# Row transfers of four expert FFNs moved to SyncE, row multiply of two of them to VectorE, output weights prepared earlier

### Which function is being tuned?

```python
# L0 (f0): 1 shared + 8 routed experts, hidden 1024, top 2
for e in range(E):
    routed_out = routed_out + cw[:, e:e + 1] * (jax.nn.silu(flat @ w1[e]) @ w2[e])
# L1 (f1): 16 experts, hidden 256, top 4 of 2 chosen groups
    h = jax.nn.silu(x2 @ W1[e].T + b1[e]) * (x2 @ W3[e].T + b3[e])
    y = y + (h @ W2[e].T + b2[e]) * we[:, None]
# L2 (f2): 32 experts, hidden 128, top 6 of 40, where 8 experts return x itself
    gate, up = jnp.split(x @ Wgu.T, 2, axis=-1)
    out = out + we[:, None] * (jax.nn.silu(gate) * up @ Wd.T)
# L3 (f3): 8 experts, hidden 1024, top 1
```

### What was edited?

- All four FFNs: SyncE issues the store of the rows and, when it has landed, their loads, at a fixed place among the weight loads (before load 9, 10, 10 and 8 of the FFN); ScalarE no more.
- f1, f2: VectorE multiplies by the row, Pool no more; the output products come at `s - lag - 2`, with lag 7 and 13 for 6 and 11; output weights are split `lead` = 2 and 7 steps before the row is used, in 5 and 11 slots for 4; `prod` has `lag + 2` buffers.
- f1, f2: the rows are loaded in four pieces (1, 3, then the rest of the first half, then the second half) for three.
- f1, f2: 7 and 9 steps of the router run before the first unit (0 and 2 before), and the turn comes at step 3 and 4 for 4 and 6.
- f2: Pool adds the zero experts' part when the rows have landed, no longer after unit 24.

```diff
-        dn = [(u + self.lag, ...) for u in range(0, self.units, self.dn_load)]
+        dn = [(u + self.lag - self.lead, ...) for u in range(0, self.units, self.dn_load)]
...
-FFNS = [Ffn("f0", 9, 8, False, 8, 9, 2, T, 1, 0, 1, 1), Ffn("f1", 16, 2, True, 16, 16, 4, T, 3, 6, 2, 4),
-        Ffn("f2", 32, 1, True, 40, 33, 6, T, 5, 11, 4, 8), Ffn("f3", 8, 8, False, 8, 8, 1, OWN, 1, 0, 1, 1)]
+FFNS = [Ffn("f0", 9, 8, False, 8, 9, 2, T, 1, 0, 0, 1, 1, 9), Ffn("f1", 16, 2, True, 16, 16, 4, T, 3, 7, 2, 2, 4, 10),
+        Ffn("f2", 32, 1, True, 40, 33, 6, T, 5, 13, 7, 4, 8, 10), Ffn("f3", 8, 8, False, 8, 8, 1, OWN, 1, 0, 0, 1, 1, 8)]
...
-            def rows_out(self, act):
-                self.wait(act, "cwt", 1)
-                act.dma_start(self.cw_dram, self.cwt).then_inc(self.sem("rows_out"), 16)
-            def rows_in(self, act):
-                self.wait(act, "rows_out", 16)
+            def rows(self, sp):
+                self.wait(sp, "cwt", 1)
+                sp.dma_start(self.cw_dram, self.cwt).then_inc(self.sem("rows_out"), 16)
+                self.wait(sp, "rows_out", 16)
                 for i, (a, b, tile) in enumerate(self.chunks):
-                    act.dma_start(tile, ...)
+                    sp.dma_start(tile, ...)
...
-                self.wd = [... for s in range(4)]
+                self.wd = [... for s in range({"f1": 5, "f2": 11}[p])]
-                self.prod = [... for s in range(f.lag + 4)]
+                self.prod = [... for s in range(f.lag + 2)]
-                first = 2
-                self.chunks = [(0, first, ...), (first, cut, ...), (cut, f.rows, late)]
+                first, second = 1, 4
+                self.chunks = [(0, first, ...), (first, second, ...), (second, cut, ...), (cut, f.rows, late)]
...
-                return {"f1": (4, 0), "f2": (6, 0)}[self.p]
+                return {"f1": (3, 0), "f2": (4, 0)}[self.p]
...
-                    o = s - f.lag - 3
+                    o = s - f.lag - 2
...             Gated.act
-                    v, l = s - f.lag, s - f.lag - 1
+                    v, r = s - f.lag + f.lead, s - f.lag
-                        if g == 0 and 0 <= l < f.units:
-                            (high part of hid l, ahead of the activation)
+                        if 0 <= r < f.units:
+                            self.wait(act, "raws", r + 1)
+                            self.wait(act, "out", r - 2)
+                            act.copy(self.hid[r % 3][0], self.prod[r % len(self.prod)]).then_inc(self.sem("hi"), 1)
-                        if (s, g) == self.out_at:
-                            self.rows_out(act)
-                        if (s, g) == self.in_at:
-                            self.rows_in(act)
...             Gated.dve
-                if self.p == "f2":
-                    next(route)
+                for _ in range({"f1": 7, "f2": 9}[self.p]):
                     next(route)
                 for s in self.steps_range():
-                    v, l = s - f.lag, s - f.lag - 2
+                    v, r, l = s - f.lag + f.lead, s - f.lag, s - f.lag - 1
+                    if 0 <= r < f.units:
+                        row = self.weight_row(dve, r)
+                        self.wait(dve, "raw", f.groups * (r + 1))
+                        q = self.prod[r % len(self.prod)]
+                        dve.tensor_tensor(q, q, over(row, f.groups), ALU.mult).then_inc(self.sem("raws"), 1)
+                    if 0 <= l < f.units:
+                        (low part of hid l)
...             Gated.pool
-                for v in range(f.units):
-                    pool.tensor_tensor(q, q, over(cwb, f.groups), ALU.mult).then_inc(self.sem("raws"), 1)
-                    if self.p == "f2" and v == 24:
-                        (two operations for the zero experts)
+                if self.p == "f2":
+                    (the two operations)
...             Plain.act
-                        if (u, g) == (1, f.groups - 1):
-                            self.rows_out(act)
-                        if (u, g) == (2, 0):
-                            self.rows_in(act)
...
         def _(sp):
             tok_load(sp)
+            rows_at = {PLACE[f"{x.p}_up", 0] + x.f.loads_first: x for x in (f0, f1, f2, f3)}
             for k, (_, _, words) in enumerate(LOADS):
+                if k in rows_at:
+                    rows_at[k].rows(sp)
                 if k >= RING:
                     sp.wait_ge(*freed(k - RING))
```

More of the change, by code:

```diff
@@ L39, with __init__ @@
 class Ffn:
-    def __init__(self, name, units, mt, gated, experts, rows, top, width, ahead, lag, up_load, dn_load):
+    def __init__(self, name, units, mt, gated, experts, rows, top, width, ahead, lag, lead, up_load, dn_load, loads_first):
         self.name, self.units, self.mt, self.gated = name, units, mt, gated
         self.experts, self.rows, self.top, self.width = experts, rows, top, width
-        self.ahead, self.lag = ahead, lag
-        self.up_load, self.dn_load = up_load, dn_load
+        self.ahead, self.lag, self.lead = ahead, lag, lead
+        self.up_load, self.dn_load, self.loads_first = up_load, dn_load, loads_first
         mats = 2 if gated else 1
@@ L59, in loads @@
         up = [(u - self.ahead, f"{self.name}_up", u // self.up_load, self.up_load * self.up_w) for u in range(0, self.units, self.up_load)]
-        dn = [(u + self.lag, f"{self.name}_dn", u // self.dn_load, self.dn_load * self.dn_w) for u in range(0, self.units, self.dn_load)]
+        dn = [(u + self.lag - self.lead, f"{self.name}_dn", u // self.dn_load, self.dn_load * self.dn_w) for u in range(0, self.units, self.dn_load)]
         return [x[1:] for x in sorted(up + dn, key=lambda x: x[0])]
-FFNS = [Ffn("f0", 9, 8, False, 8, 9, 2, T, 1, 0, 1, 1), Ffn("f1", 16, 2, True, 16, 16, 4, T, 3, 6, 2, 4),
-        Ffn("f2", 32, 1, True, 40, 33, 6, T, 5, 11, 4, 8), Ffn("f3", 8, 8, False, 8, 8, 1, OWN, 1, 0, 1, 1)]
+FFNS = [Ffn("f0", 9, 8, False, 8, 9, 2, T, 1, 0, 0, 1, 1, 9), Ffn("f1", 16, 2, True, 16, 16, 4, T, 3, 7, 2, 2, 4, 10),
+        Ffn("f2", 32, 1, True, 40, 33, 6, T, 5, 13, 7, 4, 8, 10), Ffn("f3", 8, 8, False, 8, 8, 1, OWN, 1, 0, 0, 1, 1, 8)]
 def columns(*parts):
@@ L707, in turn @@
                 mm.then_inc(self.sem("cwps"), 1)
-            def rows_out(self, act):
-                self.wait(act, "cwt", 1)
-                act.dma_start(self.cw_dram, self.cwt).then_inc(self.sem("rows_out"), 16)
-            def rows_in(self, act):
-                self.wait(act, "rows_out", 16)
+            def rows(self, sp):
+                self.wait(sp, "cwt", 1)
+                sp.dma_start(self.cw_dram, self.cwt).then_inc(self.sem("rows_out"), 16)
+                self.wait(sp, "rows_out", 16)
                 for i, (a, b, tile) in enumerate(self.chunks):
-                    act.dma_start(tile, self.cw_dram[a:b, :].unsqueeze(0).broadcast_to([P, b - a, self.f.width])).then_inc(self.sem(f"rows{i}"), 16)
+                    sp.dma_start(tile, self.cw_dram[a:b, :].unsqueeze(0).broadcast_to([P, b - a, self.f.width])).then_inc(self.sem(f"rows{i}"), 16)
             def weight_row(self, eng, u):
@@ L927, in place @@
                 self.wu = [[al.take(f"{p}wu{s}{x}", f.up_w, dtype=fr) for x in ("hi", "lo")] for s in range(self.slots)]
-                self.wd = [[al.take(f"{p}wd{s}{x}", f.dn_w, dtype=fr) for x in ("hi", "lo")] for s in range(4)]
+                self.wd = [[al.take(f"{p}wd{s}{x}", f.dn_w, dtype=fr) for x in ("hi", "lo")] for s in range({"f1": 5, "f2": 11}[p])]
                 cut = f.rows // 2
@@ L932, in place @@
                 self.hid = [[ar.take(f"{p}hid{s}{x}", f.groups, w, dtype=fr) for x in ("hi", "lo")] for s in range(3)]
-                self.prod = [ar.take(f"{p}prod{s}", f.groups, w) for s in range(f.lag + 4)]
+                self.prod = [ar.take(f"{p}prod{s}", f.groups, w) for s in range(f.lag + 2)]
                 self.sig = [ar.take(f"{p}sig{s}", w) for s in range(2)]
                 late = ar.take(f"{p}rowsb", f.rows - cut, w)
-                first = 2
-                self.chunks = [(0, first, early[:, 0:first, :]), (first, cut, early[:, first:cut, :]), (cut, f.rows, late)]
+                first, second = 1, 4
+                self.chunks = [(0, first, early[:, 0:first, :]), (first, second, early[:, first:second, :]), (second, cut, early[:, second:cut, :]), (cut, f.rows, late)]
             def bank(self, G, i):
@@ L942, in steps_range @@
             def steps_range(self):
-                return range(self.f.units + self.f.lag + 3)
+                return range(self.f.units + self.f.lag + 2)
             @property
             def turn_at(self):
-                return {"f1": (4, 0), "f2": (6, 0)}[self.p]
[L949 to L955, removed]
+                return {"f1": (3, 0), "f2": (4, 0)}[self.p]
             def pe(self, pe):
@@ L987, in output @@
                     for m in range(f.mt):
```

(36 more changed lines are left out.)

### Where does the old version spend its time?

How to read it: one execution, slowest core, us unless ns; L and a number is a source line. 1 busy time by engine, 2 the same in 40 slices (tenths; PEclk the granted TensorE clock), 3 DMA queues, 4 the chain that set the end, 5 groups by cost and what they waited for, 6 DMA issues and landing times.

```text
span 679.0 us, 15988 instructions; the slowest of 8 cores (669.6 to 679.0 us)
## 1 busy us (share of the span) xinstructions
PE 615.2 (91%) x5333; PEld 570.2 (84%) x5333; DVE 425.9 (63%) x1024; ACT 322.7 (48%) x806; POOL 140.5 (21%) x166
## 2 busy tenths in 40 slices
PE   6899998699999999897899999997798899989997
PEld 5799888699999989786898866787798788878997
DVE  1677757667787467675996267565798547981101
ACT  2823226354364156454655256454465477633341
POOL 0122110002534000001731000000753036660100
PEclk8999899988999999999899999998699999999999
DMA  8613342653333035436214440116743310105930
GB/s 242 228 65 128 127 153 94 251 193 125 135 103 105 3 125 187 173 146 210 99 56 175 155 141 1 63 64 174 273 160 125 125 63 1 64 0 167 281 145 9
DMA packets 14285, 87.17 MB, mean 128 GB/s; under 512 B 1596, under 2 KB 2046, under 8 KB 6142
## 3 DMA queue, kind: packets, MB, share of 16 engines
q1 hardware_dynamic: 12656, 77.90, 33.1%
q10 hardware_dynamic: 1550, 8.26, 4.0%
HBM read 85.95 MB, written 0.20 MB: 127 GB/s over the span
## 4 chain that ended last, share of the span: by engine, by line
PE 68%; DVE 10%; issue 9%; ACT 7%; DMA 5%; ACTq 1%; POOL 0%; DVEq 0%; SPq 0%; POOLq 0%
PE ps L267 29%; PE ps L741 4%; PE ps L1148 4%; PE ps L186 4%; PE ps L400 2%; PE ps L1859 2%; DMA f_rows<-cwt 2%; DVE hb L2006 1%; DMA vecs<-in_vecs 1%; PE ps L439 1%; PE ps L1515 1%; PE ps L1493 1%; PE ps L215 1%; PE ps L1326 1%; PE ps L1302 1%
## 5 line engine op out<-in xcount | busy, mean ns | idle before, releaser
L186 PE MATMUL ps<-consts 128*128 128x128 f32 x382 | 54.4, 283 | 1.7 <-DVE HT L1429 1.6
L186 PEld LDWEIGHTS ps<-consts 128*128 128x128 f32 x382 | 47.9, 194 | 8.8 <-issue 8.5
L1255 POOL TENSOR_TENSOR HT<-HT,f0scaled 128x516 f32<-128x516 f32 x8 | 27.0, 3373 | 106.0 <-DVE f0scaled L1209 105.8
L2006 DVE TENSOR_TENSOR_SCAN hb<-dA,h,ps 128x256 f32<-128x256 f32 x64 | 42.4, 723 | 6.9 <-PE ps L1869 5.0
L1171 ACT ACTIVATE f0raw<-ps 128x516 f32<-128x516 f32 x36 | 21.9, 608 | 51.8 <-PE ps L267 44.9
L1072 POOL TENSOR_TENSOR f2prod<-f2prod,f2rowsa 128x258 f32<-128x258 f32 x16 | 13.3, 867 | 115.8 <-DMA f2rowsa<-f_rows 115.8
L1176 ACT ACTIVATE f3hid<-ps,vecs 128x130 f32<-128x130 f32 x64 | 20.1, 365 | 32.9 <-PE ps L741 32.9
L1859 PE MATMUL ps<-dg,dt 128*128 128x256 f32 x128 | 33.5, 384 | 0.9 <-DVE hb L2006 0.9
L1207 DVE SCALAR_TENSOR_TENSOR f3scaled<-ps,vecs,f3rows 128x130 f32<-128x130 f32 x16 | 4.8, 348 | 44.0 <-PE ps L1148 33.1
L1939 ACT ACTIVATE dA<-d,a3c 128x256 f32<-128x256 f32 x64 | 28.3, 500 | 8.1 <-DVE hb L2006 7.5
L1072 POOL TENSOR_TENSOR f1prod<-f1prod,f1rowsa 128x516 f32<-128x516 f32 x8 | 11.5, 1470 | 98.4 <-DMA f1rowsa<-f_rows 98.4
(11 more groups left out here) (600 smaller groups left out, 2215.6 us busy)
## 6 DMA issues: line engine op xcount, KB each, us to landing
ring<-in_w_f_up SPq DMA_DIRECT2D x33, 1024.0 KB, 5.6
ring<-in_w_f_dn SPq DMA_DIRECT2D x25, 1024.0 KB, 6.7
ring<-in_w_a SPq DMA_DIRECT2D x8, 706.0 KB, 17.2
ring<-in_w_a SPq DMA_DIRECT2D x8, 577.5 KB, 4.5
f2rowsb<-f_rows ACTq DMA_DIRECT2D x1, 2193.0 KB, 20.7
f2rowsa<-f_rows ACTq DMA_DIRECT2D x1, 1806.0 KB, 13.3
ring<-in_w_a SPq DMA_DIRECT2D x4, 384.0 KB, 3.9
f1rowsb<-f_rows ACTq DMA_DIRECT2D x1, 1032.0 KB, 10.5
```

The lines of the kernel that those rows point to most:

```text
L186: pe.matmul(ps[:, bank, 0:P], x, x, start=True, stop=True)
L1255: pool.tensor_tensor(self.h[:, :, 0:w], self.h[:, :, 0:w], self.scaled[u % 2], ALU.add).then_inc(self.sem("added"), 1)
L2006: ins = dve.tensor_tensor_scan(hb3[q % HB][:, i, :], dA3[q % DA][:, i, :], state_in(q)[:, i, :], h03[:, ct, n:n + 1], ALU.mult, ALU.add)
```

### How fast was the old version?

| | |
|---|---|
| three runs | 681.77 us median (680.79 to 688.35) |
| the profiled execution's own time | 680.51 us |
| its span, slowest core (core 6) | 679.0 us (all cores 669.6 to 679.0) |
| busy PE, DVE, ACT, POOL | 615.2, 425.9, 322.7, 140.5 us |
| f0, about | 101 to 226 us of the span |
| f1, about | 285 to 376 us |
| f2, about | 441 to 536 us |

### What happened to the run time?

New time over old: 0.967, so faster.

| | before | changed |
|---|---|---|
| first timing, median of 4 | 681.62 us (680.79 to 688.35) | 675.8 us (660.37 to 694.86) |
| ratio, first timing | 1 | 0.967, interval 0.9566 to 0.9774 |
| second timing, another chip, medians | 687.04 us | 666.25 us |
| ratio, second timing | 1 | 0.9664, interval 0.9603 to 0.9726 |
| span of the profiled execution, slowest core | 679.0 us | 658.8 us |

The ratios compare undisturbed executions alone; the median of 675.8 us also counts executions in which the cores of one die (cores 0 to 3 or 4 to 7) showed a lower clock. 0.967 of 681.62 us is 659.1 us: the change takes off about 22 us; the two profiled spans differ by 20.2 us.

What follows compares the result with a forecast made beforehand. TensorE, busy 91% of the span, was taken to bound every FFN, with its stops and low clock recoverable. Gains of 7.4 + 7 + 12 = 26.4 us from 681.8 gave about 655 us, 647 to 667 for 8 times in 10.

Steps and rivals of the forecast that it cites:

- ScalarE's wait in f0: f0: SyncE takes over the wait for the row store; 4.83 us TensorE idle plus about 2.6 us clock, 7.4 us gained.
- The rows come earlier: f1: turn 2.9 us earlier and load right after the store; first row 4 to 5 us earlier, 7 us gained.
- VectorE just fits: f2, per unit: VectorE needs 1.95 us against 2.15 us for TensorE's 18 matmuls, so it keeps pace.
- The tails: Ends of f1 and f2: TensorE's short waits, 1.6 us in f1 and about 2.8 us in f2, counted among recoverable losses.
- The early router: f1, f2: turn one step (2.9 us) earlier in f1; f2 starts later behind seven more router steps, within its 12 us.
- The sum: All FFNs: gains of 7.4 us in f0, 7 in f1 and 12 in f2, 26.4 us off 681.8.
- worst case: f1, f2: VectorE stands or lags 0.5 us per unit in 48 units, stops kept: 690 us; slower by over 1%, 0.03.

Runs made afterwards that it cites:

- the first four experiments: Kernel before with SyncE's rows alone, 0.9715; changed kernel with multiply on Pool, 0.9715, with tail cast order turned, 0.9615, with router put back, 0.9763.

### Why the forecast of 655 us held, and where its terms were off

The measured outcome, 0.967 of the time before or about 22 us less, has one main cause: who waits for the row store, and what the DMA engines carry meanwhile. With that part alone, the kernel before with SyncE issuing store and loads, the time was 0.9715 of before (0.968 to 0.975); the whole change, timed on two chips, was at 0.967 and 0.9664. All the rest of the change is worth little net, since what it gains in the bodies of f1 and f2 (first to last sigmoid) it gives back in their tails (from there to the next norm).

**ScalarE's wait in f0, forecast at 7.4 us gained: right mechanism, too small.** ScalarE stood 4.87 us for the store, TensorE 4.83 us behind it, and then worked at half clock. The stage fell from 127.8 to 117.4 us, by 10.3 us. On the slowest cores TensorE's idle time fell from 10.9 to 4.7 us, which holds more than that one stop, and the loss to the clock from 4.5 us to nothing. (The clock's loss is PE's busy time times what the granted clock lacks to 1, in stretches of 2.5 us.) The forecast counted 2.6 us of clock and left out the smaller stop ahead, of 1.36 us, and the second spell of half clock at 156 us. When Pool issued the rows instead, the median f0 fell as well, to 119.7 us, so it is enough that the engine that waits has no work of its own at that time. But its store was slow (5.8 to 7.8 us to the first row load), and on three of eight cores the rows then came too late for the first scaling, and f0 took 122.5 to 125.3 us.

**The rows come earlier, forecast as 4 to 5 us in f1: 8.3 us.** Counted from the first sigmoid, the first row load went out after 10.8 us for 19.1 in f1, and after 11.3 for 15.9 in f2 (medians of eight cores). In f1 4.1 us of this are the earlier turn of the router's weights into rows, forecast at 2.9, and 4.2 us are that the load follows the store at once; ScalarE's program had it 5.7 us behind the store, at a fixed step. The forecast had both terms and sized them too small. What it did not have is what sets the store's own time. In f0 it fell from 5.7 to 1.4 us, because SyncE stands in its program for the turned weights (`cwt`) and holds its weight loads of 1 MB back, so the small store finds the DMA engines idle. When Pool issued the rows and SyncE went on loading, the first row load went out 6.7 us (f0) and 6.0 us (f2) after the store, and f2's body stayed at 70.7 us (70.3 before); with SyncE's rows alone it was 65.7. In the changed kernel's f2 SyncE itself had issued a weight load 1.3 us ahead, and it took 4.5 us; with the turn put back to its old steps that load was 4.5 us ahead, and it took 1.6. The Trainium skill, page "DMA: Bandwidth & Descriptors", section "Queues, rings and completion order", says that each DMA engine takes turns between the queues it has work for, packet by packet. A store of 9 KB behind 2 MB of loads on another queue nevertheless took 5.2 us here, with the DMA engines busy for a share of 0.92, against 1.4 us without them; the measurement decides how much such turns save.

**VectorE just fits, forecast at 1.95 us a unit in f2 against TensorE's 2.15: right in the bodies.** Its multiply took 0.42 us for 258 columns and 0.69 for 516, and the operations of f1 that had taken up to 1.69 us beside Pool took 0.69. TensorE's idle time fell from between 5.7 and 7.5 us to 1.6 us in f1's body, and from between 8.8 and 11.7 us to between 2.5 and 3.1 us in f2's. With the multiply given back to Pool, all else as changed, the splits took 1.18 to 1.69 us again and both bodies 61.9 us, for 58.6 and 58.1. VectorE never stood for a row. That Pool and VectorE hold each other up is what the Trainium skill, page "SBUF — State Buffer", section "SBUF: two separate sides", says: the two share a pair of ports, which one of them locks for a whole instruction, and an operation of VectorE with two inputs in SBUF needs it against a Pool operation that reads SBUF. By that rule, the traces agree: 1.69 for 0.69 us for the splits, but 0.47 us for the product that reads PSUM, beside Pool too.

**The tails, forecast as 1.6 us (f1) and 2.8 us (f2) of waits to be taken away: the step that failed.** They became 6.4 and 4.7 us longer. Pool's multiply had run ahead on an engine of its own. On VectorE it stands in a loop: row multiply, ScalarE's cast of the hidden values, ScalarE's cast of the next output weights, VectorE's split of them, next row multiply. In f1 that is 2.69 us a unit for five units, where TensorE needs 12 matmuls of 0.12 us, about 1.4 us: an estimate of 6.3 us for a measured 6.4. TensorE, fed too slowly, also showed half clock in the trace (0.54 from 345 to 350 us), which could pass for the cause. It is not: f1's tail took 23.2 us on all eight cores, on those where TensorE lost about 3 us to the clock and stood idle for about 5 us as on those where it lost nothing and stood 7.2 us. And with ScalarE's two casts in the other order for these steps alone, the loop was 1.81 us, f1's tail 18.6 us for 23.2, f2's 17.2 for 21.0, and the kernel took 660.79 us where the kernel before took 686.23. The larger lead of the output weights moved the splits earlier, but with lag 7 and lead 2 five of f1's sixteen still fall into the tail.

**The early router, forecast as part of the gain in f1 and f2, with a later start as its price: not shown.** Put back, with all else as changed, the bodies took 57.3 and 58.0 us, no more than with it. The price is there, 1.73 us of idle at f2's start for 0.25 before and 0.59 with the router put back.

**The sum.** Forecast 7.4 + 7 + 12 = 26.4 us; the stages gave 10.3 in f0, 1.5 in f1 (7.9 less 6.4) and 7.7 in f2 (12.4 less 4.7), 19.5 us together. The scan stage behind them was 1.1 us longer, and that is the clock: on cores without half clock there it took 76.0 us before and 75.6 us after, on the others 77.4 to 77.6 and 77.0 to 78.6. An under-sized f0 covered over-sized f1 and f2: that 655 us was as near to 659 as it was is in part luck. The forecast's worst case does not add up either: 681.8 less 7.4 for f0, with 0.5 us more in each of 48 units, is 698 us, not 690. It did not come, since VectorE kept pace in the bodies.

### What carries over to other kernels?

A transfer that goes out and comes back should be issued by a queue whose engine has nothing else to do, and it should find the other traffic held: put it into the stream of the big loads, ahead of them, not beside them. When an operation moves from a side engine to one in the chain, look at the drain (the last steps, when no new units enter) as well as at the steady state: there the other engines no longer hide it, and the order of two independent casts was worth 4.6 us in one stage. A low clock beside short waits need not be the cause of a long stage: compare cores that show it with cores that do not, and take away the wait and see.

### What did the hardware show that was not expected?

A row store of 9 to 33 KB took, in f0 to f2, 5.2 to 7.8 us from its issue to that of the loads that wait for it when 1 to 2 MB of loads had been issued 0.3 to 1.5 us before on another queue, and 4.1 to 5.7 us when 1 MB had been issued 1.3 us before on its own. With the core's DMA engines near idle behind it (a share of at most 0.18 in the first 1.4 us) it took 1.4 to 2.1 us in most cases. It took 2.7 to 4.3 us in f2, and 3.0 to 3.6 us in f1 on three cores, when the kernel before had SyncE's rows alone; the core's own traffic does not explain those, and their cause is open.

On the chip of the first four experiments, cores 0 to 3 showed a granted clock between TensorE's two levels in most of f0 with TensorE busy without a break. With the router put back, cores 4 to 7 showed it too, from 150 to 170 us, and then the full clock again. That run, core 3 and then core 5:

```profile
160.00:170.00 10.00, 10.00 (x77) 10.00 (x77) 7.12 (x14) 6.43 (x12) 3.04 (x2) 0.81 0.47 166
...
180.00:190.00 10.00, 10.00 (x81) 10.00 (x80) 7.25 (x14) 4.09 (x9) 5.29 (x1) 0.88 0.36 120
```

```profile
160.00:170.00 10.00, 10.00 (x77) 10.00 (x77) 9.36 (x17) 5.64 (x11) 4.78 (x1) 0.82 0.32 117
...
180.00:190.00 10.00, 10.00 (x87) 10.00 (x86) 7.89 (x15) 6.22 (x12) 3.81 (x2) 1.00 0.35 118
```

This made f0 up to 4.6 us longer on core 3 than on cores 4 to 6. The Trainium skill, page "TensorE: Matmul & The Clock Gate", section "Part 1: The HAM clock gate", names a limit of 13/16 of the clock, 0.81, for a whole die while three or more of its cores run dense matmuls. The rows bear it out in part: 0.81 or 0.82 stood in the stretch from 160 to 170 us of both cores, and from 170 us on it was the cores of one die together that stayed below 1.00. They differ in that cores 4 to 7 went back to 1.00 with TensorE as busy as before, and that on the first chip f0 of the changed kernel lost nothing to the clock on six of eight cores; the measurement decides. A part of f0's 10 us can be lost again on such a chip: f0 took 117.4 us on the first chip, 119.8 to 121.0 on this one and 118.9 on the third. What the kernel before loses there was not traced.
